# Copying the transposed halves of the scores from PSUM: ScalarE in place of VectorE

## The diff under test

`parts_out` moves from VectorE's list to ScalarE's. It waits for the same counters and writes the same tile; a copy on VectorE becomes an Identity activation on ScalarE. On VectorE it stood after `pairs8` and after `weight_sum`; on ScalarE it stands in steps 5 and 10 of a tile, after `a_cut` of the step and `a_weight` of the step before. For the first tile it stands between and after the chunks of the hidden values, for which the loop over them is cut in two and the table loads move out of the function.

```diff
+            def parts_out(t, q, part):
+                act.wait_ge(S["sp_turned"], 2 * t + part + 1)
+                need(act, S["a_fill"], 2 * NA * (t - 1))
+                need(act, S["d_fill"], 2 * ND * (t - 1))
+                f(splitT[q][:, 4 * part:4 * part + 4, :].rearrange("p h t -> p (h t)"),
+                  ps[:, 3, :], ACT.Identity).then_inc(S["sp_evac"], 1)
...
+                    if n in (5, 10) and comes(t + 1):
+                        parts_out(t + 1, 1 - q, n // 10)
...
-                hidden_values(grp)
+                act.preload_act_table_set("gelu_and_others")
+                if grp:
+                    hidden_values(grp, (0, CG // 2))
+                else:
+                    hidden_values(grp, (0, 1))
+                    parts_out(0, 0, 0)
+                    hidden_values(grp, (1, CG // 2))
+                    parts_out(0, 0, 1)
+                act.preload_act_table_set("natural_log_exp_and_others")
...
-            def parts_out(t, q, part):
-                dve.wait_ge(S["sp_turned"], 2 * t + part + 1)
-                need(dve, S["a_fill"], 2 * NA * (t - 1))
-                need(dve, S["d_fill"], 2 * ND * (t - 1))
-                v.tensor_copy(splitT[q][:, 4 * part:4 * part + 4, :].rearrange("p h t -> p (h t)"),
-                              ps[:, 3, :]).then_inc(S["sp_evac"], 1)
...
                 if more:
                     pairs8(nxt, r)
-                    parts_out(nxt, r, 0)
                     pairs_drop8(nxt, r)
...
                     weight_sum(nxt, r)
-                    parts_out(nxt, r, 1)
...
-                    parts_out(0, 0, 0)
                     weight_sum(0, 0)
                     biases(0, 0)
-                    parts_out(0, 0, 1)
```

More of the change, by code:

```diff
@@ L936, in _, with hidden_values @@
             fence(act, STAGES)
-            def hidden_values(grp):
-                act.preload_act_table_set("gelu_and_others")
-                with act.Fori(grp * CG, (grp + 1) * CG) as c:
+            def hidden_values(grp, pairs):
+                with act.Fori(grp * CG + 2 * pairs[0], grp * CG + 2 * pairs[1]) as c:
                     for n in range(EB):
@@ L944, in hidden_values @@
                           ps[:, HB[grp][n % len(HB[grp])], :], ACT.Gelu).then_inc(S["hid_done"], 1)
-                act.preload_act_table_set("natural_log_exp_and_others")
             def scores_out(t, q):
```

## What the kernel has to compute

```python
sim = jnp.einsum('pbnhd,hkpd->pbnhk', q, keys)          # 2 halves x 8 heads x 32 keys
sx, ix = top_k(sim[0], 16); sy, iy = top_k(sim[1], 16)
all_scores = sx[..., :, None] + sy[..., None, :]         # flattened, per head
scores, pk = top_k(all_scores, 16)
h = einsum('bnd,bnhkd->bnhk', xn, table_down[indices])
h = gelu(h) * softmax(scores)
out = einsum('bnhk,bnhkd->bnd', h, table_up[indices])
x = layernorm(x + out)
```

## Baseline

| what | value |
|---|---|
| median of 3 runs | 885.92 us |
| profiled execution, own time | 888.49 us |
| profiled execution, span | 886.7 us |
| busy, whole span | PE 821.7, DVE 684.2, ACT 715.1, POOL 387.2 us |
| busy in seven windows of 20 us between 640 and 820 us (140 us) | PE 139.62, DVE 137.95, ACT 132.99, POOL 84.23 us |
| granted TensorE clock in these windows | 1.00 |
| chain that ended last | DVE 19%, issue 5%, PE 2%, DVEq 1% of the span |

### Its profile

How to read it: one execution, slowest core, us unless ns; L and a number is a source line. 1 busy time by engine, 2 the same in 40 slices (tenths; PEclk the granted TensorE clock), 3 DMA queues, 4 the chain that set the end, 5 groups by cost and what they waited for, 6 DMA issues and landing times. The chain is left out here.

```text
span 886.7 us, 19622 instructions
## 1 busy us (share of the span) xinstructions
PE 821.7 (93%) x4467; PEld 594.6 (67%) x4467; DVE 684.2 (77%) x4161; ACT 715.1 (81%) x1239; POOL 387.2 (44%) x507
## 2 busy tenths in 40 slices
PE   5896889989868899999999999988999999999997
PEld 4332556656426677787787778766778778878875
DVE  3355666853167399999999999914999999999982
ACT  3785463445686799999999998959999999999996
POOL 0100005323022356665655656623656566565552
PEclk9998999999888899999999999999999999999999
DMA  8000000000000000000000000000000000000000
GB/s 211 1 0 0 0 1 0 0 1 0 0 0 1 1 1 4 7 3 3 6 3 3 6 3 4 5 7 0 2 8 4 3 6 3 3 6 3 3 4 10
DMA packets 13978, 7.24 MB, mean 8 GB/s; under 512 B 1373, under 2 KB 13809, under 8 KB 13937
## 3 DMA queue, kind: packets, MB, share of 16 engines
q1 hardware_dynamic: 13936, 6.78, 2.8%
HBM read 4.68 MB, written 2.10 MB: 8 GB/s over the span
## 5 line engine op out<-in xcount | busy, mean ns | idle before, releaser
L509 PE MATMUL ps<-ident,arena 128*128 128x128 f32 x1933 | 294.2, 275 | 9.5 <-DMA arena<-in_x 9.1
L509 PEld LDWEIGHTS ps<-ident,arena 128*128 128x128 f32 x1933 | 242.3, 142 | 57.9 <-issue 15.1
L960 ACT ACTIVATE arena<-ps,arena 128x512 bf16<-128x512 f32 x384 | 269.2, 702 | 9.6 <-PE ps L697 9.4
L967 ACT ACTIVATE arena<-ps,arena 128x512 f32<-128x512 f32 x384 | 271.0, 706 | 0.5 <-PE ps L703 0.3
L697 PE MATMUL ps<-sel,att_lo 128*128 128x512 f32 x384 | 199.3, 520 | 7.1 <-DVE att_lo L1296 3.4
L445 POOL TENSOR_TENSOR arena<-arena 128x512 f32<-128x512 f32 x64 | 81.8, 1278 | 187.0 <-DVE arena L1303 187.0
L703 PE MATMUL ps<-arena,neg_ident 128*128 128x512 bf16 x384 | 146.7, 382 | 1.9 <-ACT arena L960 1.9
L436 POOL TENSOR_TENSOR arena<-arena 128x512 f32<-128x512 f32 x128 | 131.4, 1051 | 11.2 <-PE ps L509 6.3
L1303 DVE SCALAR_TENSOR_TENSOR arena<-ps,arena 128x512 f32<-128x512 f32 x128 | 95.3, 745 | 35.0 <-PE ps L506 35.0
L697 PEld LDWEIGHTS ps<-sel,att_lo 128*128 128x128 f32 x384 | 73.3, 191 | 51.6 <-ACT arena L967 41.4
L1235 DVE MATCH_REPLACE8 arena<-arena 128x32 f32<-128x32 f32 x512 | 82.9, 176 | 0.0
(11 more groups left out here) (186 smaller groups left out, 1421.4 us busy)
## 6 DMA issues: line engine op xcount, KB each, us to landing
arena<-in_x SPq DMA_DIRECT2D x4, 512.0 KB, 6.2
out<-arena SPq DMA_DIRECT2D x32, 64.0 KB, 1.5
arena<-in_table_down SPq DMA_DIRECT2D x1, 512.0 KB
arena<-in_ffn_wq SPq DMA_DIRECT2D x1, 512.0 KB, 7.1
w<-in_W SPq DMA_DIRECT2D x2, 256.0 KB, 5.7
up<-in_table_up SPq DMA_DIRECT2D x1, 512.0 KB, 6.0
wsq<-in_squares SPq DMA_DIRECT2D x1, 320.0 KB
arena<-in_keys SPq DMA_DIRECT2D x2, 64.0 KB
```

The costliest lines, as they stand in the source:

```text
L509: return mm(dst, src, idn, is_transpose=True, start=start, stop=stop, skip_group_check=True)
L960: f(pen[n % 2], ps[:, n % RING, :], ACT.Relu, bias=cutb[q][:, h:h + 1], scale=-BIG).then_inc(S["a_pen"], 1)
L967: f(mexp[n % 2], ps[:, n % RING, :], ACT.Exp, bias=nbias[q][:, h:h + 1]).then_inc(S["a_exp"], 1)
```

## On the chip

Change in run time: +2.7%.

The changed kernel takes 909.8 us (median of 4 runs, 908.62 to 911.88), the kernel before 885.19 us beside it: a ratio of 1.0273, with a 95% interval of 1.0254 to 1.0291. The change makes it 24.6 us slower, and the time lies above the range that was given.

A forecast was written before the change was run, and what follows sets the result against it. The prediction took a TensorE-ScalarE loop, barely faster than VectorE's, to bound the tiles once copies were added: 0.47 us less 0.15 to 0.2 us a tile, about 9 us over 31 tiles on 885.9; forecast 894.5 us, range 885 to 902.

The forecast's parts named there:

- TensorE and ScalarE form a loop of their own, barely faster than VectorE's: In the loop over 32 tiles, these two engines were taken to pace themselves, ahead of VectorE by 0.15 to 0.2 us a tile.
- The wait of ScalarE for VectorE ahead of its small exponential: ScalarE's 0.64 us wait; without it the next eviction would start at the same moment, just after TensorE's fill ends.
- The first copy: Copy on ScalarE after penalty 5, where TensorE is behind with output products; claimed hidden in ScalarE's slack.
- The second copy: Copy on ScalarE after penalty 10, where TensorE waits for ScalarE; claimed to go through, costing 0.47 us a tile.
- About 0.3 us, times 31 tiles about 9 us: Net added time: each tile gains 0.47 us and gives back 0.15 to 0.2 us of waits for VectorE.
- 885.9 plus 9 is 895 us: Final sum for the whole kernel: time before the change plus the added tile time, giving 895 us.
- The rival: VectorE alone sets the pace, ScalarE's pauses absorb both copies, a tile falls some 0.25 us, to 878 us; chance faster 0.17.

## Review

### Why the prediction was wrong: the work was priced, the place of the code was not

The main cause of the outcome is that taking the copies out of VectorE's list shifted its second loop, the one over the tiles of the second group, to a place in the program where, in five rounds, part of its code was loaded again after the jump back. That is about 14 us of the 24.6 us: with 35 idle memsets (each writes a column that nobody reads) ahead of the loop, which put it back to its old place, the changed kernel took 895.5 us instead of 909.8. The other 10.7 us (895.5 against 884.8 us of the kernel before) are one of the two copies of a tile on ScalarE, at a place where TensorE waits for ScalarE.

Point by point:

- **"TensorE and ScalarE form a loop of their own, barely faster than VectorE's", by 0.15 to 0.2 us a tile: right.** With only the first of the two copies moved, the chain that ended last left VectorE (DVE 2%), and a tile fell from 17.00 to 16.84 us, by 0.16 us. In the whole change VectorE lost 26.4 us of busy time and the chain that ended last went from VectorE (19%) to TensorE (65%).
- **The wait of ScalarE for VectorE ahead of its small exponential is worth nothing, since TensorE's fill ends at the same moment: right.** With the change ScalarE no longer waits for VectorE there; it waits 0.58 us for that fill instead.
- **The first copy (of four heads, in step 5 of ScalarE's 12 steps, after its penalty) is hidden: right.** Moved alone it made the kernel 2.4 us faster (882.3 us); it took the place of waits of ScalarE.
- **The second copy (of the other four heads, in step 10) goes through in full: right.** Moved alone it gave 895.3 us, where both together gave 895.5. Against the 16.84 us of a tile with the first copy alone moved, the tile takes 17.33 us, 0.49 us more; the copy delays ScalarE's next instruction by 0.47 us, and behind it ScalarE runs on without a wait into the next tile.
- **"About 0.3 us, times 31 tiles about 9 us": right in size for the work.** Measured, 0.34 us a tile, and 10.7 us with the loop at its old place.
- **"885.9 plus 9 is 895 us": wrong, and this step alone.** It took the time to be the work of the lists alone. The sum had no term for the program itself: fewer instructions on VectorE mean that everything behind them starts earlier in its code. The second loop began at instruction 1,474 instead of 1,509 by the built program. The packets of the instruction queue went from 27 to 51, VectorE waited 21.4 us in all at the first work of the loop, and about 14 us of that came through. In the kernel before nothing warns of this: there are no such waits, for its loops stood well, by luck.
- **The rival, that VectorE alone sets the pace and the time falls to 878 us, did not come about.** Its half that is true is the 0.16 us a tile above.

That the waits are the place of the code and not the new order of work is shown from both sides: the changed work with the loop back in its place has none of them, and the kernel before, its work untouched and its loop shifted by 80 idle memsets, has them too and takes 900.7 us. Idle memsets as such do not decide it either: they take the waits away in one kernel and bring them in the other.

On such waits the Trainium skill, in "Runtime: NRT & Kernel Launch", section "Instruction fetch mechanics", says that instructions are fetched ahead in order only, and that a taken branch whose target lies outside the two blocks that are held forces a fetch of the target's block before work can go on. The trace agrees: the 2.34 us stand right behind the jump back, an instruction packet starts 0.3 us after VectorE stopped, and 24 more packets were loaded in all. That section speaks of blocks of 16 KiB; the packets in these rounds carried 8,192 bytes each, half of it, and the measurement decides.

Left open: how the place decides. Four cases were seen in the second group, counted by the built program: a loop from 1,509 ran without waits in all its lengths (320 instructions, 309, and 315 with one copy moved), one from 1,474 (309) and one from 1,589 (320) waited. The traces give a hint. The second wait stands before the fourth instruction of the loop in the changed kernel and before the seventeenth in the shifted kernel before, which is place 1,477 and place 1,605, 128 apart. If code comes in pieces of 128 instructions with a border there, an inference from these two places, the loops that waited lie in four pieces and the others in three; no run was made to test it. The second waits (1.85 and 0.87 us) differ by what VectorE still had to run: the second wait ended 2.1 to 2.4 us after the first in all ten rounds, and 3 instructions filled that time in one kernel and 16 in the other.

### What to carry to other kernels

When an edit adds or removes instructions on an engine that runs long loops, look first for issue waits at the first work of a loop's body and at the packets of the instruction queue; if they changed, put the loop back with idle instructions in an idle stretch before you judge the edit. In this loop of two engines an added instruction was paid only where the other engine waits for this one: the same copy cost nothing in step 5 and 0.49 us a tile in step 10, so price each place by itself, by the wait that stands behind it. A wait that a change removes is worth nothing if the next instruction was to wait for something else until the same moment.

### What the hardware showed that was not expected

The jump back of a loop on VectorE came with about 4.2 us of waits a round (2.34 + 1.85 us) in one place of the code and none in another, with the same body. In the fuller VectorE list of the kernel before, shifted by 80 idle memsets, five such rounds cost 15.9 us with 16.0 us of waits: all of it came through. In the changed kernel, 21.4 us of waits cost about 14 us; VectorE had 26.4 us less to do there, and so some room left.
